# Attention and expert layer on one core: weighted values ahead of the half-precision split, bias on the image, token sums on ScalarE, fp32 token rows, no GpSimd in routing

## What was changed

In each attention step ScalarE makes the weighted values' high half right behind the exponential, and the probabilities' high half after it; VectorE makes the low half at once, and its other work of the step goes behind it. The projection bias is added to the image by ScalarE once the normalised image has been made, so that the sums need no bias, and ScalarE takes them out of PSUM. The normalised token rows stay in fp32: they go to DRAM as 256 floats instead of two halves of 256, and the tiles are split behind the gather, by ScalarE and VectorE (`gathered_low`), after two fp32 transposes. GpSimd's row subtractions are gone, its one-hot product goes to VectorE, and all expert weights are split ahead of the second image's inverse root. The expert loop runs the hidden product two steps behind the turn (one before), the result five (four before), the scatter eight gathers behind (seven before). New semaphores and the lines that only follow from these changes are cut below.

```diff
-        xrows = nc.dram_tensor("token_rows_dram", (T, 2 * C), F16).ap()
+        xrows = nc.dram_tensor("token_rows_dram", (T, C), F32).ap()
...
-        yn16 = [val[b][:, :, :].rearrange("p a c -> p (a c)").bitcast(F16).rearrange("p (a c) -> p a c", a=NT) for b in range(B)]
+        rows = [val[b][:, :, :] for b in range(B)]
...
-        RESULT_LAG = 4
+        RESULT_LAG = 5
...
-                for n in range(8, 14) if b == 0 else range(14, 16):
-                    stage_load(n)
-                sp.wait_ge(row_low, b + 1)
                 if b == 0:
-                    sp.wait_ge(row_low_v, 1)
-                sp.dma_start(xrows[b * N:(b + 1) * N, :].rearrange("(j p) c -> p j c", p=P), yn16[b]).then_inc(row_out, 16)
+                    for n in range(8, 16):
+                        stage_load(n)
+                sp.wait_ge(yn_ready, b + 1)
+                sp.dma_start(xrows[b * N:(b + 1) * N, :].rearrange("(j p) c -> p j c", p=P), rows[b]).then_inc(row_out, 16)
 
...
                 PL.tensor_tensor(Pt[1][:, n % 2, :], prob[:, n % 2, :], Pt[0][:, n % 2, :], ALU.subtract).then_inc(p_low, 1)
-                if n == 10:
+                if n == 9:
                     rstd(0)
             def expert_low(n):
...
-
-            def rows_low(b):
-
-                pool.wait_ge(row_high, b + 1)
-                js = slice(0, NT if b else NT // 2)
-                PL.tensor_tensor(yn16[b][:, js, C:2 * C], yn[:, js, :], yn16[b][:, js, 0:C], ALU.subtract).then_inc(row_low, 1)
 
             def cross_products(b):
...
             rstd(2)
-            context_low(1)
-            rows_low(0)
             for n in range(10, 12):
                 expert_low(n)
+            context_low(1)
+            for n in range(12, 2 * E):
+                expert_low(n)
             rstd(3)
-            for n in range(12, 14):
-                expert_low(n)
-            rows_low(1)
-
-            pool.wait_ge(hot_ready, 1)
-            PL.tensor_tensor(onehot_t[:, :, 0:TILES], hot, token_id.unsqueeze(2).to_broadcast([P, 2 * TT, TILES]), ALU.mult).then_inc(hot_weighed, 1)
-            for n in range(14, 2 * E):
-                expert_low(n)
 
             pool.wait_ge(row_out, 16 * B)
             pool.wait_ge(idx_ready, 1)
-            for i in range(TILES + 7):
-                if i == 7:
+            for i in range(TILES + 8):
+                if i == 8:
                     pool.wait_ge(idx_ready, 2)
                 if i < TILES:
                     if i >= 6:
                         pool.wait_ge(x_turned, i - 5)
                     pool.indirect_dma_start(gx[:, i % 6, :], None, xrows, bass.IndirectOffsetOnAxis(idx[:, 0, i:i + 1], 0)).then_inc(gathered[i % 6], 16)
-                s = i - 7
+                s = i - 8
                 if s >= 0:
...
 
+            def with_bias(b, k):
+
+                act.wait_ge(h32_ready, b * CC + k + 1)
+                ACTV(x_sb[b][:, k, :], x_sb[b][:, k, :], ACT.Identity, bias=cols[:, BP, k:k + 1]).then_inc(x_biased, 1)
+
+            def take_tokens(b):
+
+                act.wait_ge(sums_full, NT * (b + 1))
+                for j in range(0, NT, 2):
+                    ACTV(t1[:, b, j:j + 2, :], psV[:, j:j + 2, :], ACT.Identity).then_inc(sums_taken, 1)
+
             def token_norm():
 
                 act.wait_ge(xshift_ready, 1)
+                act.wait_ge(sums_taken, NT // 2)
                 for j in range(NT):
                     last = ACTV(xn[:, j, :], t1[:, 0, j, :], ACT.Identity, bias=trs[:, 2, j:j + 1], scale=trs[:, 1, j:j + 1])
...
                 for j in range(NT):
-                    last = ACTV(yn[:, j, :], t1[:, b, j, :], ACT.Identity, bias=trs[:, 2, j:j + 1], scale=trs[:, 1, j:j + 1])
+                    last = ACTV(rows[b][:, j, :], t1[:, b, j, :], ACT.Identity, bias=trs[:, 2, j:j + 1], scale=trs[:, 1, j:j + 1])
                 last.then_inc(yn_ready, 1)
...
+            for k in range(CC):
+                with_bias(0, k)
 
             for n in range(B * NT):
                 act.wait_ge(bias_ready, n + 1)
                 if n >= 2:
                     act.wait_ge(p_low, n - 1)
                 ACTV(prob[:, n % 2, :], psS, ACT.Exp, bias=sm[:, 2, n:n + 1], accum_out=sm[:, 3, n:n + 1]).then_inc(s_exp, 1)
-                act.wait_ge(s_exp, n + 1)
+                act.wait_ge(recip_ready, n + 1)
                 if n >= 2:
                     act.wait_ge(sums_full, n - 1)
+                ACTV(u[0][:, n % 2, :], uT[:, n % 2, 0:C], ACT.Identity, scale=sm[:, 4, n:n + 1]).then_inc(u_high, 1)
+                act.wait_ge(s_exp, n + 1)
                 ACTV(Pt[0][:, n % 2, :], prob[:, n % 2, :], ACT.Identity).then_inc(p_high, 1)
-                act.wait_ge(recip_ready, n + 1)
-                ACTV(u[0][:, n % 2, :], uT[:, n % 2, 0:C], ACT.Identity, scale=sm[:, 4, n:n + 1]).then_inc(u_high, 1)
                 if n in (1, 2):
                     z_high(0, n - 1, 1)
                 if n == 2:
                     normalise(1)
+                if 3 <= n <= 5:
+                    attn_weight_high(n - 3)
...
+                if n in (4, 5):
+                    with_bias(1, n - 4)
...
                     z_high(1, n - 8, 1)
-                if n == 11:
+                if n == NT:
+                    take_tokens(0)
+                if n == 10:
...
                 ACTV(bo16[0], bo_row[:, :], ACT.Identity, scale=N * SPEC_SCALE).then_inc(bo_high, 1)
 
+            take_tokens(1)
...
             y_hi(1)
-            for n in range(8, 10):
+            for n in range(8, 12):
+                expert_high(n)
+            cx_hi(1)
+            for n in range(12, 2 * E):
                 expert_high(n)
             normal_rows(0)
-            cx_hi(1)
-            rows_high(0)
-            for n in range(10, 12):
-                expert_high(n)
             turned_tokens(1)
-            for n in range(12, 14):
-                expert_high(n)
             normal_rows(1)
-            rows_high(1)
...
                 act.wait_ge(x_turned, s + 1)
-                if s >= 2:
-                    act.wait_ge(hid_full, s - 1)
-                ACTV(xT[:, s % 2, :], psx[s % 2], ACT.Identity).then_inc(x_taken, 1)
+                if s >= 3:
+                    act.wait_ge(hid_full, s - 2)
+                ACTV(xT[0][:, s % 3, :], psx[s % 2], ACT.Identity).then_inc(xt_high, 1)
 
...
 
-            for i in range(TILES + 1):
+            for i in range(TILES + 2):
                 if i < TILES:
                     take_gathered(i)
-                if i >= 1:
-                    hidden_values(i - 1)
+                if i >= 2:
+                    hidden_values(i - 2)
 
             def weigh(q):
...
+                dve.wait_ge(hot_ready, 1)
+                V.tensor_tensor(onehot_t[:, :, 0:TILES], hot, token_id.unsqueeze(2).to_broadcast([P, 2 * TT, TILES]), ALU.mult).then_inc(hot_weighed, 1)
                 for q in range(0, 2 * TT, 8):
...
 
+            def gathered_low(s):
+
+                dve.wait_ge(xt_high, s + 1)
+                if s >= 3:
+                    dve.wait_ge(hid_full, s - 2)
+                V.tensor_tensor(xT[1][:, s % 3, :], psx[s % 2], xT[0][:, s % 3, :], ALU.subtract).then_inc(xt_low, 1)
+
...
                 if n == NT + 1:
-                    dve.wait_ge(late_in, 16 * 6)
-                    take_tokens(0)
+                    token_moments(0, range(0, 4))
                 score_max(n)
                 if n + 1 < B * NT:
                     take_values(n + 1)
 
+                if n == 1:
+                    group_mean(1)
+                if n == 2:
+                    group_scale(1)
+                if n == 10:
+                    norm_shift()
+                if n == 11:
+                    dve.wait_ge(xn_ready, 1)
+                    fold_odd(0)
+                if n == 12:
+                    fold_sum(0)
+                if n == 13:
+                    fold_even(0)
+                if n == 14:
+                    xf_low(0, 1)
+                if n == 15:
+                    x_low(0, 0, 1)
+
+                weigh_values(n)
+                weigh_low(n)
+
                 if n == 0:
                     channel_stats(1)
                 if n == 2:
-                    group_scale(1)
-                if n in (9, 10):
-                    last = token_moments(0, range(4 * n - 36, 4 * n - 32))
-                if n == 11:
-                    norm_shift()
-                if n == 12:
-                    dve.wait_ge(xn_ready, 1)
-                    fold_odd(0)
-                if n == 13:
-                    fold_even(0)
-                if n == 15:
-                    x_low(0, 0, 1)
-
-                weigh_values(n)
-                if n == 1:
-                    group_mean(1)
-                if n == 2:
                     group_affine(1)
+                if n in (1, 2):
+                    z_low(0, n - 1, 1)
                 if 3 <= n <= 5:
                     attn_weight_low(n - 3)
-                if n == 10:
```

(65 more changed lines are left out.)

14 lines of the change are left out of this document (1 added, 13 removed).

## What the kernel has to compute

```python
# 1. convolutional attention with residual
h = group_norm(x) * w + b                      # 32 groups
q, k, v = conv1x1(h, wq, bq), conv1x1(h, wk, bk), conv1x1(h, wv, bv)
p = softmax(q.T @ k * C**-0.5)                 # 1024 x 1024 for each image
x = x + conv1x1(v @ p.T, wp, bp)
# 2. auto-correlation attention on tokens, in the Fourier domain
t = to_tokens(x)
t = t + auto_correlation(ln(t), Wq, Wk, Wv, Wo)   # top-k delays, 8 heads
# 3. mixture of experts: 8 experts, top 2, hidden size 384
y = ln(t)
gates, which = softmax(top2(y @ Wg + bg))
t = t + sum_of_two(gate * (gelu(y @ W1[e] + b1[e]) @ W2[e] + b2[e]))
out = from_tokens(t)
```

## The kernel as it stood

| what | value |
|---|---|
| median of 3 runs | 462.44 us (461.38 to 466.39) |
| profiled execution, its own time | 459.92 us |
| span of the profiled execution | 458.1 us |
| mean granted TensorE clock | 0.882 of full speed |
| busy: PE, DVE, ACT, POOL | 358.2, 332.5, 209.4, 206.5 us |
| PE busy in 48 to 66, 66 to 90, 90 to 117, 117 to 150 us | 16.35, 22.32, 26.19, 31.28 us |
| low half of weighted values, DVE L952, 128x256, 16 times | 30.0 us, mean 1875 ns |
| low half of probabilities, POOL L484, 16 times | 34.2 us, mean 2139 ns |
| token sums of the first image, DVE L959, four instructions | 2.47 us |
| inverse root of the second variances, POOL L472, at 286.74 us | 2.54 us |
| row subtraction of the second image, POOL L498, at 297.00 us | 4.06 us |
| first gather issued | at 317.76 us |

### One profiled run, no edit

The page is one execution under the profiler, slowest core; times in us unless marked ns, Lnnn a source line. Parts: engine busy times, 40 slices in busy tenths (PEclk is TensorE's granted clock), DMA queues, the critical chain, the costliest instruction groups (busy, mean ns, idle before and its releaser), DMA issues.

```text
span 458.1 us, 8194 instructions
## 1 busy us (share of the span) xinstructions
PE 358.2 (78%) x2923; PEld 254.6 (56%) x2923; DVE 332.5 (73%) x682; ACT 209.4 (46%) x407; POOL 206.5 (45%) x152
## 2 busy tenths in 40 slices
PE   0989979999999997989787879302698988788433
PEld 0846656666556653555247736301697877777322
DVE  3667565678786798669998867798487877766275
ACT  1234736343764351315232372710686776676233
POOL 3203453124323220056364534556467777776422
PEclk9899999999999998979895598655799999999855
DMA  8900000000000520000236022520323333333295
GB/s 241 395 33 1 1 0 2 1 0 2 1 0 2 148 83 0 2 0 2 69 104 195 2 69 70 160 92 11 82 69 98 103 96 104 93 99 100 76 332 200
DMA packets 27047, 35.95 MB, mean 78 GB/s; under 512 B 7328, under 2 KB 22560, under 8 KB 26880
## 3 DMA queue, kind: packets, MB, share of 16 engines
q1 hardware_dynamic: 20880, 22.98, 15.8%
q0 software_dynamic: 3952, 10.37, 7.7%
q10 hardware_dynamic: 2176, 2.10, 1.4%
HBM read 26.13 MB, written 9.31 MB: 77 GB/s over the span
## 4 chain that ended last, share of the span: by engine, by line
PE 39%; DVE 25%; POOL 13%; issue 10%; DMA 7%; ACT 4%; ACTq 1%; SPq 0%; DVEq 0%; POOLq 0%
PE ps L1448 21%; POOL expert_rows_dram L562 6%; PE ps L1549 5%; POOL late L558 5%; DMA late<-token_rows_dram,idx 3%; DVE t L1290 2%; DMA late<-in_L_conv_wp_dram 2%; DVE tiles L1227 2%; DVE u_l L952 2%; PE ps L1681 2%; PE ps L1695 2%; DVE sm L937 2%; PE ps L1659 1%; PE ps L1605 1%; DVE work L1034 1%
## 5 line engine op out<-in xcount | busy, mean ns | idle before, releaser
L484 POOL TENSOR_TENSOR tiles<-tiles 128x1024 f16<-128x1024 f32 x16 | 34.2, 2139 | 83.9 <-ACT tiles L709 83.9
L562 POOL DMA_INDIRECT expert_rows_dram<-late,idx x39 | 42.6, 1093 | 20.4 <-DVE late L1280 12.5
L1549 PE MATMUL ps<-u_h,tiles 128*128 128x256 f16 x256 | 44.5, 272 | 3.6 <-DVE u_l L952 3.4
L558 POOL DMA_INDIRECT late<-token_rows_dram,idx x39 | 39.1, 1003 | 14.8 <-issue 11.3
L1448 PE MATMUL ps<-l 128*128 128x512 f16 x192 | 44.1, 379 | 2.1 <-ACT tiles L705 1.6
L799 ACT ACTIVATE late<-ps,b_sb 128x128 f32<-128x128 f32 x117 | 34.6, 366 | 24.2 <-PE ps L1681 21.3
L705 ACT ACTIVATE tiles<-ps,sm 128x1024 f32<-128x1024 f32 x16 | 17.8, 1113 | 54.1 <-DVE sm L939 54.1
L1681 PE MATMUL ps<-late,fwd_hi_sb 128*128 128x128 f16 x360 | 42.2, 224 | 0.0
L1681 PE MATMUL ps<-late,fwd_lo_sb 128*128 128x128 f16 x342 | 40.0, 219 | 2.0 <-ACT late L790 2.0
L952 DVE SCALAR_TENSOR_TENSOR u_l<-uT,sm,u_h 128x256 f16<-128x256 f32 x16 | 30.0, 1875 | 13.4 <-ACT u_h L711 10.9
L1695 PE MATMUL ps<-inv_hi_sb,late 128*128 128x256 f16 x180 | 38.8, 273 | 0.0
(11 more groups left out here) (312 smaller groups left out, 908.7 us busy)
## 6 DMA issues: line engine op xcount, KB each, us to landing
prep<-in_L_ffn_W_dram SPq DMA_DIRECT2D x16, 384.0 KB, 3.4
l<-expert_rows_dram SPq DMA_DIRECT2D x16, 256.0 KB, 5.6
l<-in_x_dram SPq DMA_DIRECT2D x4, 512.0 KB, 9.0
token_rows_dram<-val SPq DMA_DIRECT2D x2, 1024.0 KB, 4.6
l<-in_inv_f_dram SPq DMA_DIRECT2D x1, 1536.0 KB, 6.6
out_dram<-l SPq DMA_DIRECT2D x3, 512.0 KB, 2.8
qk<-in_L_ffn_b_dram SPq DMA_DIRECT2D x8, 128.0 KB, 3.6
fwd_hi_sb<-in_fwd_hi_dram SPq DMA_DIRECT2D x1, 768.0 KB, 11.9
```

Of the source, the lines that this page charges most:

```text
L484: PL.tensor_tensor(Pt[1][:, n % 2, :], prob[:, n % 2, :], Pt[0][:, n % 2, :], ALU.subtract).then_inc(p_low, 1)
L558: pool.indirect_dma_start(gx[:, i % 6, :], None, xrows, bass.IndirectOffsetOnAxis(idx[:, 0, i:i + 1], 0)).then_inc(gathered[i % 6], 16)
L562: pool.indirect_dma_start(yrows, bass.IndirectOffsetOnAxis(idx[:, 1, s:s + 1], 0), ysb[:, s % 4, :], None).then_inc(scattered[s % 4], 16)
L1549: last = PE.matmul(psV[:, j, :], Pt[l][:, n % 2, j * P:(j + 1) * P], u[r][:, n % 2, :], start=False, stop=(i == NT - 1), skip_group_check= ...
```

## On the chip

The kernel after takes 445.48 us (median of 10 runs, 443.28 to 449.08); the kernel before, on the same chip, 462.17 us (median of 10, 455.03 to 466.39). The medians lie further apart (ratio 0.964) than this ratio says, because it leaves out each kernel's runs that are over 1.5% above its fastest, and the kernel before has many of them. The profiled execution took 444.56 us, with a span of 442.8 us beside 458.1 us.

What follows compares the result with a forecast made beforehand. It took TensorE as nearly full in the attention loop, VectorE as setting routing's end, and GpSimd's issue as full in the expert loop. Sum: 462.4 - 4 - 1.5 - 7 + 2 = 452 us, range 445 to 460.

Steps and rivals of the forecast that it cites:

- attention loop: Attention loop: 4 us less, won only from TensorE's idle time, some 6 us between 48 and 150 us.
- routing: Routing, where VectorE sets the end: products without GpSimd beside them 7 us less; counted as 7 us in the sum.
- expert loop: Expert loop, GpSimd's issue full: 2 us more, for the pace and one more step of drain.
- the inverse root's later place in GpSimd's queue: Routing: inverse root queues behind the last expert subtraction, which can cost the 1 to 2 us gained behind the second variance.
- The other cost that the prediction feared: Routing: turned tokens queue behind the first image's rows on ScalarE; with the inverse root's queue, can cost 1 to 2 us.
- Behind the loop: Behind the attention loop: 1.5 us less, as the token sums on ScalarE leave the row of waits there.
- VectorE's pace: Expert loop: the new subtraction brings VectorE to about GpSimd's pace, 2.65 us for a tile; part of the 2 us more.
- one more step of drain: End of the expert loop: the other part of the 2 us more, not priced by itself.
- the strongest way to the other side: Expert loop: VectorE takes over at 2.95 us a tile, 12 us more, and routing's start slips by 5: about 468 us.

## Afterwards

### Why the prediction was nearly right, and what it missed

The forecast was 452 us, from 462.4 less 4 (attention loop), less 1.5 (behind it), less 7 (routing), plus 2 (expert loop). The kernel takes 445.48 us, 462.17 before on the same chip, ratio 0.9737 [0.9682, 0.9792]. The time is inside the range of 445 to 460 us, at its very end: the parts were priced to within 1 us in sum, and most of the 6.5 us between forecast and time come from the clocks of the runs compared, as the last paragraph of this section shows.

**The main cause** is that VectorE no longer waits for GpSimd in routing, where VectorE sets the end. From the inverse root of the second variances to the first gather it took 31.0 us before and 22.1 us after. With the attention loop left as it was, the rows and routing part alone gives the same 22.1 us; with the attention part alone it stays at 31.0. The 8.9 us are 3.8 for the 128x128 product (4.07 to 0.29 us), 3.5 for the one-hot products (9.59 to 4.62 us, with the token product's 1.46 us added), and 1.6 between the inverse root and the 128x128 product. The timeline of the kernel before shows what kind of slowness it was. The product ends just behind GpSimd's row subtraction, at 301.2 beside 301.06:

```profile
297.00 4.06 POOL L498 TENSOR_TENSOR val<-qk,val 128x2048 f16<-128x2048 f32 x1 [4.52 <-ACT val L685]
...
297.14 4.07 DVE L1206 TENSOR_TENSOR work<-work 128x128 f32<-128x128 f32 x1
```

In the kernel after, with two of GpSimd's subtractions put back beside the one-hot products, these went from 4.62 to 7.50 us, the stretch grew from 22.1 to 25.7 us (0.7 us of it in a longer wait for TensorE ahead of the products), and the time was 449.99 us instead of 445.48. The two times are from different sessions; at granted clocks from 0.890 to 0.895 the two kernels average 450.1 us (5 runs) and 446.1 us (4 runs), 4.0 us apart. For the 128x128 product no run puts GpSimd's work back by itself; there the common end and the 0.29 us it takes without GpSimd are the evidence. The Trainium skill, page "SBUF — State Buffer", section "SBUF: two separate sides", says that VectorE and GpSimd share one pair of ports, as an exclusive lock that is held for a whole instruction, and that only a VectorE instruction with two SBUF inputs or in a two-port mode takes part. The traces agree: a two-column sum of two SBUF operands took 2.08 us beside GpSimd, and the score maximum out of PSUM took 1.22 to 1.23 us beside it and 1.18 to 1.23 us elsewhere.

**Routing: mechanism right, size short.** The prediction priced the slow products at 7 us and let another 1 to 2 us behind the second variance be eaten by the inverse root's later place in GpSimd's queue. GpSimd's queue didn't matter: the last expert subtraction ended at 276.7, and the inverse root started at 280.41, when its input came. Three instructions got shorter once nothing met GpSimd: the root itself took 1.64 us instead of 2.54, the shift behind it 0.17 instead of 1.59, and a small product of the gate 0.22 instead of 1.29, together 3.4 us. The other cost that the prediction feared came in part: the turned tokens now stand behind the first image's rows on ScalarE, the gate's product on TensorE waited 1.68 us for them, and VectorE 1.80 us for the gate's product, where it had not waited before. So 1.6 us were left.

```profile
289.32 1.59 DVE L998 SCALAR_TENSOR_TENSOR trs<-tmv,trs 128x8 f32<-128x8 f32 x1 [1.53 <-POOL trs L472]
...
291.27 1.29 DVE L1176 TENSOR_TENSOR u_h<-u_h,trs 128x64 f32<-128x64 f32 x1
```

These are of the kernel before; in the kernel after:

```profile
275.07 1.64 POOL L488 TENSOR_TENSOR l<-prep,l 128x768 f16<-128x768 f32 x1 [0.25 <-ACT l L666]
280.41 1.64 POOL L469 TENSOR_TENSOR trs<-trs,half_neg 128x8 f32<-128x8 f32 x1 [3.70 <-DVE trs L956]
...
279.99 4.05 PE L1646 MATMUL ps<-wg_sb,work 128*128 128x8 f32 x32 [1.68 <-ACT work L573]
...
282.08 0.17 DVE L980 SCALAR_TENSOR_TENSOR trs<-tmv,trs 128x8 f32<-128x8 f32 x1 [1.75 <-POOL trs L469]
...
284.15 0.19 DVE L1152 COPY u_h<-ps 128x32 f32<-128x32 f32 x1 [1.80 <-PE ps L1646]
284.37 0.22 DVE L1158 TENSOR_TENSOR u_h<-u_h,trs 128x64 f32<-128x64 f32 x1
```

**Attention loop: size right, the reason half right.** The prediction counted 4 us, out of TensorE's idle time, and 3.8 came (111.3 to 107.6 us from first to last exponential). It looked for that idle time between 48 and 150 us; the loop's first exponential is at 31.6 us, and TensorE was idle for another 0.7 us ahead of 48. It named two means, the shorter low half and the token sums on ScalarE. The shorter low half isn't enough by itself: with the order of the step alone changed, it took 0.48 us in all 16 steps, where 14 of them had taken about 2, and the loop took 112.1 us. Steps 3 to 8 were 2.6 us shorter, but a single step lost 2.9 us. ScalarE now waited for a reciprocal that stood behind the second image's channel statistics on VectorE, so GpSimd's subtraction came late, TensorE waited 2.10 us for it, and then its granted clock was 0.50 for 3.3 us. With the statistics moved as well, as the change does, the loop took 109.2 us. The token sums on ScalarE, alone, brought the exponential of step 9 forward by 2.5 us and gave 1.6 us back in the next step: 0.9 us. Order, statistics and sums together make 107.6 us, 0.7 us more than these two gains add up to: their gains at step 9 overlap, but in steps 9 to 15 each alone lost time (0.8 and 1.6 us), and together they lost 0.4.

**Behind the loop** the forecast was 1.5 us. Up to the first product of the first image's cross spectrum 1.7 us came (26.3 to 24.6 us from the last exponential), and 0.9 us up to its end. In between, one product of two SBUF operands met GpSimd's products (from 165.02 us on, 169.69 before) and took 1.78 us instead of 1.04. Kernel before, then kernel after:

```profile
170.59 1.04 DVE L1034 TENSOR_TENSOR l<-qk 128x512 f32<-128x512 f32 x1
...
165.05 1.78 DVE L1016 TENSOR_TENSOR l<-qk 128x512 f32<-128x512 f32 x1
```

The further 1.5 us up to the inverse root are within what the traces scatter there, 104.2 to 108.7 us among five kernels that share the code of that stretch. The scatter goes with the granted clock: 108.5 and 108.7 us at 0.81, 106.6 at 0.82, 105.3 and 104.2 at 0.85. The kernel after took 106.9 us at 0.86, and the rows and routing part alone 106.6 us at 0.86. So at like clock the change, which does more of the experts' splitting here, may cost 1 to 3 us in this stretch; with one trace for each kernel that is not shown.

**Expert loop: sum right, one of its terms wrong.** The 2 us were meant for VectorE's pace and for one more step of drain. The pace didn't move: 98.4 us from first to last gather in the mean of five traces with the old loop, 98.7 us in three with the new one. GpSimd sets it (23.29 us busy and some 23 pauses of 0.3 us fill the 30 us), and VectorE had more room than its terms in the sum: its busy time went from 23.09 us for 47 instructions (four a tile) to 24.72 for 55 (five a tile), which is 0.28 us more a tile, since neighbouring records overlap, and the issue pauses ahead of its weight copies fell from 8.4 us in 24 copies to 3.3 in 25. So the strongest way to the other side, VectorE taking over the loop at 2.95 us a tile, was not near. The drain is the whole cost: 15.6 to 15.8 us from last gather to last scatter, 13.3 to 13.4 before.

**Where the last 6 us come from.** By the stretches the change is worth 3.8 + 0.9 + 8.9 - 2.3 = 11.3 us, less what it may cost ahead of the inverse root, close to the 10.5 forecast, and the medians lie 16.7 us apart. TensorE's mean granted clock differs from run to run, and the time goes with it: eight runs of the kernel before with a clock of 0.895 or more average 454.6 us, fifteen below 0.890 average 462.5 us. Six runs of the kernel after at 0.895 or more average 444.3 us: at like clocks the difference is 10.3 us. The starting point of the sum, 462.4 us, was a median of three runs, and the execution profiled beside them had 0.882. The kernel before had a clock below 0.890 in 15 of 25 later runs, the kernel after in 2 of 12. Whether the change itself makes the lower clock rarer, by its shorter stretches with TensorE idle, or whether chip and hour do, no run here settles. That the time still fell inside the range is owed to the range's width and not to a step of the prediction.

### What to carry to other kernels

Look at the end times, not the means, of slow VectorE instructions with two SBUF inputs: where they end with a GpSimd instruction, the wait can be removed by starting ahead of it or by moving its work, and it is worth its whole length only where VectorE sets the end. When the order of one engine's work is changed, look at what now stands ahead of each result that it waits for: here a reciprocal behind 2.9 us of statistics cost as much as the shorter low half had won in five steps. A long wait is no loss by itself: the two-column sum that waited 2 us for GpSimd cost nothing, since nobody waited for its result. A deeper pipeline pays for its extra step at the drain, 2.3 us here, and buys no pace where another engine sets it; an instruction added to an engine that pauses can cost less than its length (0.28 us a tile for one of 0.41).

### What the runs showed of the hardware that was not expected

A VectorE instruction that meets GpSimd isn't slowed in proportion to its size: it waits for the end of GpSimd's instruction. A sum on two columns took 2.08 us beside a GpSimd instruction of 2.12 us and 0.16 us otherwise; one on 128x256 took 2.00 us and 0.48. GpSimd waits likewise: its two expert subtractions took 5.12 us beside VectorE's products and 3.23 us without them. The pauses ahead of VectorE's weight copies, whose address comes from a register, shrank from 4.6 us for 12 tiles to 1.9 us for 13 in the loop that has one more instruction for each tile ahead of them; whether that instruction is the reason was not tried by itself.

A short wait of TensorE was followed by a loss at the lower clock that was nearly as large: with the order of the attention step alone changed, TensorE waited 2.10 us, worked for 0.9 us at about full clock, and then for 3.3 us at 0.50, which made its sums 1.7 us longer. In 25 executions of the one kernel before the mean granted clock lay between 0.874 and 0.901 and the time between 452.5 and 467.0 us.
